# Two mixture-of-experts stages: tokens fetched and transposed one body ahead, results summed on TensorE

## The edit

The table columns of a block are ordered by body and buffer (`column`) instead of by block number. Each body's TensorE loop transposes the next body's first two blocks; the gathers for a block are issued a body earlier, alternating with the scatters. A body's second and third weight load wait for its first gather, and the last three for its third gather. The gathers that only advance the semaphores of `YB` carry 16 rows instead of 128. Gate products start on three tiles whose XT copy ScalarE makes; VectorE copies the other two. In the slot arithmetic several steps are reordered and share a wait. The two choices' rows are added on TensorE, by the identity in the first mixture and by diagonal matrices of the choice weights in the second, on top of the bias product; VectorE makes one addition per tile. All ten transfers back into `YG` are issued by the sync engine instead of by two engines.

```diff
-TABLE = MAXB + UB
+TURNS = 11
+TABLE = 2 * TURNS + MAXB // UB
...
+        def column(turn, b):
+
+            return turn * 2 + b if b < 2 else turn + 2 * TURNS
...
 # sync engine
                 with sp.Fori(0, triples) as i:
-                    expert = [block_expert(sp, i * UB + b, second) for b in range(UB)]
-                    load_w1(i, 0, expert[0])
-                    load_w1(i, 1, expert[1])
-                    load_w2(i, 0, expert[0])
-                    sp.wait_ge(sem("x_block_in2"), (i + before[2]) * 16 + 16)
+                    expert = block_expert(sp, i * UB, second)
+                    load_w1(i, 0, expert)
+                    sp.wait_ge(sem("x_block_in0"), (i + before[0] + 2 * second) * 16 + 16)
                     sp.sem_inc(sem("seen"), 1)
-                    load_w1(i, 2, expert[2])
-                    load_w2(i, 1, expert[1])
-                    load_w2(i, 2, expert[2])
+                    other = block_expert(sp, i * UB + 1, second)
+                    load_w1(i, 1, other)
+                    load_w2(i, 0, expert)
+                    sp.wait_ge(sem("x_block_in2"), (i + before[2] + second) * 16 + 16)
+                    sp.sem_inc(sem("seen"), 1)
+                    third = block_expert(sp, i * UB + 2, second)
+                    load_w1(i, 2, third)
+                    load_w2(i, 1, other)
+                    load_w2(i, 2, third)
...
-                collect_rows(sp, tag, triples, pairs, before, (0, 2, 4))
+                collect_rows(sp, tag, triples, pairs, before, range(NT))
...
 # GpSimd
                 for b in range(UB):
-                    gather(token_of[:, b:b + 1], b)
+                    gather(token_of[:, column(0, b):column(0, b) + 1], b)
                 if not second:
                     for b in range(UB):
                         pool.indirect_dma_start(
-                            out=YB[:, b, :], out_offset=None, in_=token_rows[tag],
-                            in_offset=bass.IndirectOffsetOnAxis(ap=token_of[:, b:b + 1], axis=0)).then_inc(sem(f"y_stored{b}"), 16)
+                            out=YB[0:16, b, :], out_offset=None, in_=token_rows[tag],
+                            in_offset=bass.IndirectOffsetOnAxis(ap=token_of[0:16, b:b + 1], axis=0)).then_inc(sem(f"y_stored{b}"), 16)
...
-                with pool.Fori(0, triples - 1) as i:
-                    for b in range(UB):
-                        gather_staged(i * UB + b, b)
-                    for b in range(UB):
-                        scatter_staged(i, b)
...
+                gather_staged(0, 0)
+                gather_staged(1, 1)
+                with pool.Fori(0, triples) as i:
+                    gather_staged(i * UB + 2, 2)
+                    scatter_staged(i, 0)
+                    gather_staged(i * UB + 3, 0)
+                    scatter_staged(i, 1)
+                    gather_staged(i * UB + 4, 1)
+                    scatter_staged(i, 2)
                 with pool.Fori(0, pairs) as i:
                     for b in range(2):
-                        gather_staged(triples * UB + (i * 2 + b), b)
-                    for b in range(2):
+                        gather_staged(triples * UB + (i * 2 + (2 + b)), b)
                         scatter_staged(triples + i, b)
...
 # ScalarE
+            def leading_features(fi):
+
+                act.wait_ge(sem("xt_mm"), 2 * fi - 3)
+                for k in range(KD):
+                    act.copy(XT[:, k, 0:3 * P], PS[:, k, 0:3 * P]).then_inc(sem("xt_ready_act"), 1)
...
 # TensorE
+            def split_features(fi):
+
+                for t in range(NT):
+                    pe.wait_ge(sem("xn_ready"), NT * fi + t + 1)
+                    for k in range(KD):
+                        dst = PS[:, k, rows(t)] if t < 3 else PS[:, 2, k * 2 * P + (t - 3) * P:k * 2 * P + (t - 2) * P]
+                        last = pe.transpose(dst, XNk[:, t, k, :], ident[0:P, 0:P])
+                    if t in (2, NT - 1):
+                        last.then_inc(sem("xt_mm"), 1)
...
+                split_features(fi)
+                pe.wait_ge(sem("xt_ready_act"), 2 * fi - 2)
                 for t in range(NT):
+                    if t == 3:
+                        pe.wait_ge(sem("xt_ready"), fi - 1)
                     last = rowprod(PS[0:P, 7, t * ne:t * ne + ne], wg, t)
...
+                tokens(0, 0)
+                tokens(0, 1)
                 with pe.Fori(0, triples) as i:
-                    tokens(i, 0)
-                    tokens(i, 1)
                     hidden(i, 0, i * UB, UB)
-
                     tokens(i, 2)
                     hidden(i, 1, i * UB + 1, UB)
                     outputs(i, 0, i * UB)
                     hidden(i, 2, i * UB + 2, UB)
+                    tokens(i + 1, 0)
                     outputs(i, 1, i * UB + 1)
+                    tokens(i + 1, 1)
                     outputs(i, 2, i * UB + 2)
                 with pe.Fori(0, pairs) as i:
-                    tokens(triples + i, 0)
-                    tokens(triples + i, 1)
                     hidden(triples + i, 0, triples * UB + i * 2, 2)
                     hidden(triples + i, 1, triples * UB + (i * 2 + 1), 2)
+                    tokens(triples + i + 1, 0)
                     outputs(triples + i, 0, triples * UB + i * 2)
+                    tokens(triples + i + 1, 1)
                     outputs(triples + i, 1, triples * UB + (i * 2 + 1))
...
                 for t in range(NT):
-                    pe.matmul(PS[0:P, t, 0:D], GWT[0:ne, rows(t)], B2[0:ne, :], start=True, stop=True).then_inc(sem("bias_mm"), 1)
+                    pe.matmul(PS[0:P, t, 0:D], GWT[0:ne, rows(t)], B2[0:ne, :], start=True, stop=False, skip_group_check=True)
+                if second:
+                    pe.wait_ge(sem("choice_weights"), 1)
+                for t in range(NT):
+                    pe.wait_ge(sem(f"collected{t}"), 32 * (second + 1))
+                    for k in range(2):
+                        last = pe.matmul(PS[0:P, t, 0:D], choice_weight[:, k, t, :] if second else ident[0:P, 0:P], YG[:, k, t, :],
+                                         start=False, stop=(k == 1), skip_group_check=True)
+                    last.then_inc(sem("bias_mm"), 1)
...
 # VectorE
+            def last_features(fi):
+
+                v.wait_ge(sem("xt_mm"), 2 * fi - 2)
+                v.tensor_copy(XT[:, :, 3 * P:N], PS[:, 2, 0:4 * P].rearrange("p (k n) -> p k n", k=KD)).then_inc(sem("xt_ready"), 1)
...
+                if second:
+                    for k in range(2):
+                        for t in range(NT):
+                            last = v.tensor_scalar(choice_weight[:, k, t, :], ident[0:P, 0:P], gwt[:, t, 2 + k:3 + k], None, ALU.mult)
+                    last.then_inc(sem("choice_weights"), 1)
...
+                for b in range(2):
+                    tokens(0, b)
+                    v.tensor_copy(staged[:, 0, b:b + 1], token_of[:, column(1, b):column(1, b) + 1]).then_inc(sem("index_staged"), 1)
                 with v.Fori(0, triples) as i:
-                    for b in range(UB):
-                        tokens(i, b, i * UB + (UB + b))
-                    for b in range(UB):
-                        outputs(i, b, i * UB + b)
+                    tokens(i, 2)
+                    stage(i + 1, 2)
+                    outputs(i, 0)
+                    tokens(i + 1, 0)
+                    stage(i + 2, 0)
+                    outputs(i, 1)
+                    tokens(i + 1, 1)
+                    stage(i + 2, 1)
+                    outputs(i, 2)
...
-            def collect(t, second, acc):
-
-                v.wait_ge(sem(f"collected{t}"), 32 * (second + 1))
-                for k in range(2):
-                    v.scalar_tensor_tensor(out=acc[:, t, :], in0=YG[:, k, t, :], scalar=gwt[:, t, 2 + k:3 + k],
-                                           in1=acc[:, t, :], op0=ALU.mult, op1=ALU.add)
-                    v.drain()
+            def collect(t, second, base, total):
+
+                v.wait_ge(sem("bias_mm"), (NT + 1) * second + 2 + t)
+                v.tensor_tensor(total[:, t, :], PS[0:P, t, 0:D], base[:, t, :], ALU.add)
```

More of the change, by code:

```diff
@@ L166, in build @@
         rows_i = sb("rows_i", [P, 2, 2, NT], I32)
+        turns_i = sb("turns_i", [P, TABLE], I32)
+        turns = sb("turns", [P, TABLE])
+        column_block = sb("column_block", [P, TABLE])
+        body_counts = sb("body_counts", [P, 4])
         rows_of = sb("rows_of", [P, 2, 2, NT])
@@ L224, in build @@
         bex = view(13760, [1, MAXB + 4])
-        bodies = view(13800, [1, MAXB // UB])
+        bodies = view(13800, [P, MAXB // UB])
         in_block = view(17000, [P, 2 * NT, TABLE], F16)
-        block_rows = view(17150, [P, 2 * NT, 2, TABLE], F16)
-        in_row = view(17450, [P, 2 * NT, BS], F16)
-        GWK = view(18100, [P, 2, NT, E2])
+        block_rows = view(17160, [P, 2 * NT, 2, TABLE], F16)
+        in_row = view(17480, [P, 2 * NT, BS], F16)
+        GWK = view(18130, [P, 2, NT, E2])
```

(92 more changed lines are left out.)

24 lines of the change are left out of this document (8 added, 16 removed).

## What the kernel has to compute

```python
def _L0_ffn_ref(x, Wg, bg, W1, b1, W2, b2):            # 8 experts, D 256, H 512
    gate_scores = x @ Wg + bg
    _, idx = jax.lax.top_k(gate_scores, 2)
    mask = jax.nn.one_hot(idx, E, dtype=x.dtype).sum(axis=-2)
    h = jax.nn.gelu(jnp.einsum('td,edh->teh', xf, W1) + b1[None], approximate=False)
    y = jnp.einsum('teh,ehd->ted', h, W2) + b2[None]
    out = jnp.einsum('ted,te->td', y, mf)
...
def _L2_ffn_ref(x, gate_w, gate_b, w1, b1, w2, b2, gamma, beta):   # 16 experts
    topk_vals, topk_idx = jax.lax.top_k(x @ gate_w + gate_b, 2)
    topk_w = jax.nn.softmax(topk_vals, axis=-1)
    h = jax.nn.relu(jnp.einsum('bsh,ehf->bsef', x, w1) + b1)
    expert_out = jnp.einsum('bsef,efh->bseh', h, w2) + b2
    sel = jnp.take_along_axis(expert_out, topk_idx[:, :, :, None], axis=2)
    y = x + jnp.sum(topk_w[..., None] * sel, axis=2)
    ... # layer norm of y with gamma and beta
...
x = x + _L0_ffn_ref(_layernorm(x)[None], ...)[0]
x = x + _L2_ffn_ref(_layernorm(x)[None], ...)[0]
```

## Baseline

| what | before |
|---|---|
| time, median of three runs | 1014.11 us (1013.94 to 1015.19) |
| the profiled execution's own time | 1013.36 us |
| its span | 1011.6 us |
| mean granted TensorE clock | 0.902 of full speed |
| TensorE matmul busy | 819.7 us (81%) |
| VectorE busy | 480.0 us (47%) |
| ScalarE busy | 241.8 us (24%) |
| GpSimd busy | 284.5 us (28%) |
| products with W1 (L1120) | 496 matmuls, 65.0 us |
| products with W2 (L1131) | 248 matmuls, 57.2 us |
| HBM read and written | 114.51 MB and 16.87 MB |

### Profiler output for the unedited kernel

One profiled execution on the slowest core, in us unless ns is written; L12 is line 12 of the kernel. 1 busy time (PEld: TensorE's weight loads), 2 busy tenths in 40 slices (PEclk: granted clock), 3 DMA queues, 4 the chain that ended last, 5 costly groups with the idle time before them and its releaser, 6 DMA issues.

```text
span 1011.6 us, 17563 instructions
## 1 busy us (share of the span) xinstructions
PE 819.7 (81%) x4243; PEld 678.1 (67%) x4243; DVE 480.0 (47%) x1442; ACT 241.8 (24%) x697; POOL 284.5 (28%) x285
## 2 busy tenths in 40 slices
PE   4858999989999976957997687389817689899995
PEld 3748887767798666846864566278715476688884
DVE  5118762256555653236558545412264533355553
ACT  1315321249876022320022121022210211000000
POOL 2038787327878404420000000134400002000000
PEclk9979999999999967987988889599957879899998
DMA  6965435526333208860000000399820002899993
GB/s 180 216 175 131 116 89 138 146 70 166 84 85 85 65 17 296 280 175 1 1 0 1 1 0 27 110 290 313 248 61 0 1 1 51 255 301 326 306 306 110
DMA packets 101889, 132.14 MB, mean 131 GB/s; under 512 B 33938, under 2 KB 67631, under 8 KB 101843
## 3 DMA queue, kind: packets, MB, share of 16 engines
q1 hardware_dynamic: 53049, 68.11, 22.1%
q0 software_dynamic: 25296, 31.65, 12.4%
q10 hardware_dynamic: 23498, 31.85, 10.3%
HBM read 114.51 MB, written 16.87 MB: 130 GB/s over the span
## 4 chain that ended last, share of the span: by engine, by line
PE 58%; DVE 12%; POOL 8%; DMA 7%; issue 6%; DVEq 3%; ACT 3%; ACTq 1%; SPq 0%; POOLq 0%
PE PS L922 24%; POOL arena L642 8%; PE PS L968 6%; PE PS L1120 5%; PE PS L978 5%; PE PS L1160 4%; PE PS L1131 4%; DMA arena<-moe_token_rows,arena 2%; DMA relation_table<-arena 1%; DVE bst L1455 1%; DMA arena<-in_L_ffn_w 1%; PE PS L1359 1%; DVE XN L1447 1%; PE PS L1238 1%; ACT arena L737 1%
## 5 line engine op out<-in xcount | busy, mean ns | idle before, releaser
L642 POOL DMA_INDIRECT arena<-relation_table,GI x160 | 196.5, 1228 | 137.9 <-issue 137.9
L922 PE MATMUL PS<-arena,XT 128*125 128x256 f32 x768 | 172.8, 388 | 8.9 <-DMA arena<-in_L_ffn_w2s 3.9
L922 PEld LDWEIGHTS PS<-arena,XT 128*125 128x125 f32 x768 | 146.7, 192 | 34.2 <-issue 10.9
L968 PE MATMUL PS<-arena 125*125 125x313 bf16 x720 | 128.7, 307 | 9.7 <-ACT arena L737 5.9
L1624 DVE TENSOR_SCALAR arena<-io,EF 125x625 bf16<-125x625 f16 x180 | 78.3, 435 | 73.9 <-PE PS L978 31.5
L968 PEld LDWEIGHTS PS<-arena 125*125 125x125 bf16 x720 | 91.3, 139 | 31.4 <-ACT arena L737 13.8
L570 POOL DMA_INDIRECT arena<-moe_token_rows,arena x35 | 33.8, 965 | 262.5 <-DVEq L1774 238.7
L2106 DVE SCALAR_TENSOR_TENSOR arena<-PS,arena 125x256 f32<-125x256 f32 x152 | 73.6, 485 | 68.6 <-PE PS L922 62.3
L978 PE MATMUL PS<-arena 125*125 x360 | 100.3, 394 | 3.5 <-DVE arena L1630 2.4
L737 ACT ACTIVATE arena<-arena,WP 125x125 bf16<-125x125 f32 x270 | 85.6, 391 | 17.6 <-DVE arena L1626 16.0
L922 PE MATMUL PS<-later_w,XT 128*125 128x256 f32 (+2 forms) x280 | 71.0, 411 | 5.0 <-ACT XT L711 4.0
(11 more groups left out here) (405 smaller groups left out, 967.0 us busy)
## 6 DMA issues: line engine op xcount, KB each, us to landing
arena<-in_L_ffn_w2s SPq DMA_DIRECT2D x76, 256.0 KB, 4.1
arena<-in_L_ffn_w2s ACTq DMA_DIRECT2D x76, 256.0 KB, 4.2
arena<-in_L_ffn_w SPq DMA_DIRECT2D x36, 512.0 KB, 6.4
arena<-in_L_ffn_W SPq DMA_DIRECT2D x26, 512.0 KB, 5.1
relation_table<-arena ACTq DMA_DIRECT2D x40, 240.0 KB
arena<-relation_table,GI POOLq DMA_INDIRECT x160, 4.3
graph<-in_edge_attr SPq DMA_DIRECT2D x1, 2400.0 KB
arena<-in_L_gnn_W SPq DMA_DIRECT2D x4, 512.0 KB, 7.9
```

The lines of the kernel that those rows point to most:

```text
L642: pool.indirect_dma_start(out=MSG[:, c, :], out_offset=None, in_=tables[layer], in_offset=bass.IndirectOffsetOnAxis(ap=GI[:, c:c + 1], axi ...
L922: last = pe.matmul(dst, XT[:, k, rows(t)], w[:, k, :] if n is None else w[:, k, n], start=start and k == 0, stop=stop_ and k == KD - 1, sk ...
L968: last = pe.matmul(PS[0:P, bank, 0:c1 - c0], OHB[:, b, i, 0:P], OHS[:, b, c0:c1], start=False, stop=False, skip_group_check=True)
```

## Measured

The edit saved 1.6% of the run time.

| what | before | after |
|---|---|---|
| median of five runs | 1015.19 us (1013.94 to 1017.06) | 998.30 us (997.41 to 999.86) |
| ratio after to before | | 0.9841, 95% interval 0.9823 to 0.9859 |
| profiled execution, own time and span | 1013.36 us, 1011.6 us | 998.3 us, 996.6 us |
| mean granted TensorE clock | 0.902 | 0.917 |

In a later session, timed once more beside the kernel before, the same changed kernel took 1001.26 us (998.99 to 1003.94, six runs), ratio 0.9881, interval 0.9851 to 0.9910. It is faster by 1.2 to 1.6%.

The account below looks back on a forecast made before the run. TensorE is nearly always busy inside bodies, so gains lie before, between and after them: 7 us in the first mixture plus 12 in the second, 19, cut to 15 for busy transfer engines: 999 us, range 990 to 1007.

Parts of the forecast that it names:

- Boundaries of the first mixture: Between bodies, TensorE's 1.15 us with only transposes shrinks by about 0.8 us at four boundaries: 3 us.
- First gather of the first mixture: Before the first body, the 6.00 us gather wait shrinks with one load ahead and 16-row YB gathers: 1.5 us.
- Gate products ahead of the last copy: First mixture: gate products start before the last XT copy, 0.5 us gained.
- Earlier tables: Second mixture: with a first gather beside one load only, they start the first body 1.5 us sooner.
- First body of the second mixture: Its last three loads hold the chain 12.90 us; earlier first gather and tables shorten it by 4 us.
- Full bodies that can give little: Second mixture: transfer engines already 0.95 busy at 325 GB/s, so only 1 us counted.
- Pairs of the second mixture: Last pair's 6.71 us gather wait, issued a body earlier, gives 2 us net; pair boundaries give 1.5 us.
- The two tails: End of each mixture: one VectorE addition per tile goes and TensorE adds the rows, 2 us each.
- The strongest way to the other side: Weights reach seven three-block bodies 3 us late: 21 us lost against 17 gained, 1018 us; slower 0.06.
- The cut from 19 to 15 us: Whole forecast lowered because the same bytes must pass transfer engines already so busy.

## Review

### Why the prediction was right

The forecast was 999 us, 15 us less; measured were 998.30 us, and 12.5 to 16.9 us less in two sessions. The time was right, and the main mechanism too; several terms were not, and that they cancelled is luck.

The main cause is what was argued: the next body's transposes, token copies and gathers, done a body ahead, take VectorE and the gathers off the boundary between bodies. The bodies of the two mixtures gave 2.61 and 4.42 us, 7.0 of the 13.2 us that the mixtures gave (3.16 and 4.11 us in a second trace); a full body of the second mixture went from 12.22 us, with TensorE still for 0.72 us at its boundary, to 11.24 us without a stop. With the transposes and copies put back behind a body's last product, in bodies of three, and the gathers behind its scatters, the kernel took 1010.63 us (ratio 0.9968), the bodies grew by 9.75 us, and TensorE again stood still at every boundary, 0.46 us, and lost 0.27 us more because the products behind a stop no longer start before the product ahead ends. That is more than the change had gained there, because that order also issues the gathers later than either kernel: about half of the 9.75 us is waits for gathers at the pairs.

- Boundaries of the first mixture, 3 us forecast: 2.61 us in the bodies. Right.
- First gather of the first mixture, 1.5 us: 1.42 us (8.57 to 7.15). Right in size, and holding the loads back is needed for it: with them no longer held back, and nothing else changed, the first product came at 11.00 us. That is also 2.4 us later than in the kernel before, which had three loads ahead too; what in the new order costs this, no run shows.
- Gate products ahead of the last copy, 0.5 us in the first mixture: 1.18 us there, 1.65 in the second. With the gate put back behind the full copy the stretch grew by 0.6 and 0.8 us; between two traces at nearly the same clock (0.50 and 0.51) the first mixture's split was worth 0.9 us. The term was too small. Some 0.9 us of the second is a clock of 1.00 where the kernel before was granted 0.69.
- Earlier tables, part of the 1.5 us earlier start of the second mixture's bodies: nothing. The reordered slot arithmetic took 13.86 and 15.52 us, before 13.92 and 15.48. The gate and the first gather brought 2.1 us all the same.
- First body of the second mixture, 4 us shorter: this step failed. From its first product to the next body's it took 17.68 us before (654.62 to 672.30) and 18.21 after (645.45 to 663.66). The forecast took the 12.90 us that the load holds the chain for time that TensorE loses; TensorE stood still for only 3.3 us of that body (1.38, 1.18 and 0.74 us), so its standing still did not hold 4 us. The pacing then left the transfer engines at 141 GB/s in the 8.5 us before, where they had moved 241, and pushed the bytes into the body, at 305 GB/s instead of 275; TensorE stood still for 3.85 us, all of it for weights. Without the pacing this body took 16.50 us and started 1.1 us later. Tables to second body took 26.68 us before, 26.76 after and 26.11 without the pacing.
- Full bodies that can give little because the transfer engines were 0.95 busy at 325 GB/s, 1 us: also wrong. The three bodies behind the first gave 3.2 us (36.90 to 33.71), since the stop at their boundary is gone; full bodies of the kernel after moved 305 to 348 GB/s at shares of 0.93 to 0.98. A share of 0.95 was no ceiling. The Trainium skill's page "DMA: Bandwidth & Descriptors", section Specifications, gives about 358 GB/s as the HBM limit of a core. The second trace of the changed kernel does not bear that out: one of its full bodies, in the first mixture, moved 364 GB/s over 11.4 us (window and length come first; granted clock, the transfer engines' share and GB/s last):

```profile
397.90:409.29 11.39, 11.39 (x79) 10.70 (x78) 2.81 (x12) 4.60 (x13) 5.39 (x6) 1.00 1.02 364
```

- Pairs of the second mixture, 3.5 us with the late gather: 1.8 us (25.65 to 23.89). The late gather is gone, but of the 6.71 us that it held the chain TensorE had stood still for only 1.52; the transposes remain in TensorE's stream, those of a body that never runs stand in the last one, and a wait of 0.65 us for ScalarE's activation is new.
- The two tails, 4 us: 0.2 and 1.3 us, from the last eviction to the fifth tile. This step failed as well. The later tiles did come 1.63 to 2.01 us apart instead of 2.30. But a gather for a body that never runs stands before the last scatter (from the last eviction to the first transfer back 3.83 us before, 4.79 and 4.61 after), and the first tile waits for TensorE, whose work the forecast put at nothing: its eight matmuls for two tiles take 3.79 us at a granted clock of 0.50. They start 0.43 us apart; the products with W2, nearly the same size, start 0.22 us apart at a clock of 1.00 in the last body. With the rows added on VectorE but everything else kept, the time from that first transfer's issue to the fifth tile was only 0.5 us longer in each mixture.

The strongest way to the other side, weights that reach every body of three late, did not come: behind the first body the trace has only single waits of up to 0.7 us for weights or activations. The cut from 19 to 15 us was made for the transfer engines; the missing 4 us and more were lost in the first body and the tails instead. The mixtures gave 13.2 us, and 1.8 us came in that trace from stages that the change does not touch; in a second trace of the changed kernel the mixtures gave 13.8 us and the other stages nothing. So the total was better than its reasons, and its closeness is luck.

Left open: what the earlier gathers are worth apart from the earlier transposes and copies, since both were put back together; whether the changed kernel gains nearer 1.2 or 1.6%, and why the granted clock of the second gate differs between traces.

### What to carry to other kernels

Where an engine that is busy inside a loop body stands still at its boundary, move the next body's preparation between the last products: boundaries of 0.7 to 1.0 us each were worth more than any of the smaller steps, and the transfers that feed them must be issued earlier along with them. Do not read a busy share of 0.95 as a ceiling, nor the time that a load holds a chain as time that TensorE loses, and before a load's start is moved, count what it shares the engines with: pacing the loads sped the first gather and slowed the first body. Price the engine that takes work over at the clock it will have there: the row sums ran at 0.50. Work for an iteration that never runs is not free where it stands before the last store.

### What the runs showed of the hardware

- Behind a stop of 0.46 us sixteen matmuls added 2.05 us to the chain instead of 1.78, at a granted clock of 1.00 in both (408.08 with the tokens at the boundary, 410.45 in the changed kernel); without a stop the first of them starts 0.16 us before the matmul ahead ends.
- Over 11 us the transfer engines moved 348 GB/s at a share of 0.98, and 318 GB/s at the same share in another body: the share does not tell the rate.
- GpSimd was busy for 0.85 us with an indirect gather of 16 rows and for 0.94 to 1.02 us with one of 128 rows in the changed kernel: an eighth of the rows saved a tenth of the time.
- Ten transfers issued by one engine brought the first tile 3.2 us after the first issue; six and four from two engines at once, 4.2 and 4.8 us. Both added on VectorE. That the first tile then competes with fewer transfers is the likely reason, not tested by itself.
